# Softmax lead of two head groups, and a causal mask added by VectorE, in a two-layer decoder

**Profiler page.** The page is one execution under the profiler, slowest core; times in us unless marked ns, Lnnn a source line. Parts: engine busy times, 40 slices in busy tenths (PEclk is TensorE's granted clock), DMA queues, the critical chain, the costliest instruction groups (busy, mean ns, idle before and its releaser), DMA issues. The chain is left out here.

```text
span 1283.4 us, 27098 instructions
## 1 busy us (share of the span) xinstructions
PE 929.0 (72%) x8080; PEld 714.4 (56%) x8111; DVE 819.2 (64%) x2209; ACT 711.0 (55%) x2761; POOL 353.2 (28%) x786
## 2 busy tenths in 40 slices
PE   3999999983800000689967999999999877877673
PEld 3777777762400000578856777777777634444372
DVE  4455555545899978765664666666666548787535
ACT  2777776754400000322227899999898647777543
POOL 2123333320000200410000354444445345555400
PEclk8999999997755555699998999999999779899887
DMA  6400000001431130200000000000000000000001
GB/s 162 117 2 0 0 0 0 0 2 33 39 49 30 23 58 1 66 1 1 0 0 1 2 2 0 0 0 0 0 0 1 2 1 1 0 0 0 1 1 33
DMA packets 29850, 20.09 MB, mean 16 GB/s; under 512 B 6960, under 2 KB 28352, under 8 KB 29552
## 3 DMA queue, kind: packets, MB, share of 16 engines
q1 hardware_dynamic: 27648, 17.22, 7.0%
q10 hardware_dynamic: 2144, 2.18, 0.7%
HBM read 15.18 MB, written 4.21 MB: 15 GB/s over the span
## 5 line engine op out<-in xcount | busy, mean ns | idle before, releaser
L413 ACT ACTIVATE plain_prob<-plain_psc,plain_negmax 128x128 f32<-128x128 f32 x512 | 184.2, 400 | 0.0
L413 ACT ACTIVATION_READ_ACCUMULATOR plain_prob<-plain_psc,plain_negmax 128x1 f32 x512 | 123.0, 240 | 0.0
L961 PE MATMUL dtw_hi_bank<-const_f_sb,dtw_enter 16*128 16x16 f32 x2 | 0.6, 366 | 157.5 <-PEq L906 157.5
L451 DVE TENSOR_REDUCE plain_negmax<-plain_psc 128x4 f32<-128x512 f32 x128 | 87.9, 687 | 38.7 <-PE plain_psc L270 38.6
L628 ACT ACT_TABLE_LOAD x3 | 3.8, 1283 | 180.1 <-PEq L958 168.6
L333 PE MATMUL plain_ppt<-const_f_sb,plain_prob 128*128 128x128 f32 x512 | 80.0, 280 | 23.7 <-DVE plain_prob L443 23.3
L413 ACT ACTIVATE rope_prob<-rope_psc,rope_negmax 128x128 f32<-128x128 f32 x256 | 90.7, 378 | 5.5 <-DVE rope_negmax L451 5.5
L413 ACT ACTIVATE causal_prob<-causal_psc,causal_negmax 128x128 f32<-128x128 f32 x256 | 90.9, 381 | 1.6 <-DVE causal_negmax L451 1.6
L443 DVE TENSOR_TENSOR plain_prob<-plain_prob,plain_share 128x512 f32<-128x512 f32 x128 | 88.9, 695 | 4.4
L425 ACT ACTIVATE plain_probT<-plain_ppt 128x512 f32<-128x512 f32 x128 | 78.9, 617 | 23.0 <-PE plain_ppt L333 22.7
L961 PEld LDWEIGHTS dtw_hi_bank<-const_f_sb,dtw_enter 16*128 16x128 f32 x2 | 0.5, 308 | 157.6 <-issue 157.6
(11 more groups left out here) (389 smaller groups left out, 2613.1 us busy)
## 6 DMA issues: line engine op xcount, KB each, us to landing
raw_L_attn_w_qkv<-in_L_attn_w_qkv_dram SPq DMA_DIRECT2D x3, 512.0 KB, 11.3
w_L_ffn_c_fc<-in_L_ffn_c_fc_dram SPq DMA_DIRECT2D x1, 1536.0 KB, 7.2
w_L_attn_w_qkv<-in_L_attn_w_qkv_dram SPq DMA_DIRECT2D x1, 1536.0 KB, 6.5
dist_dram<-dtw_a SPq DMA_DIRECT2D x4, 256.0 KB, 2.3
out_dram<-x_all SPq DMA_DIRECT2D x1, 1024.0 KB, 5.1
cost_dram<-dtw_cost SPq DMA_DIRECT2D x3, 258.0 KB, 4.0
dtw_here<-cost_dram SPq DMA_DIRECT2D x3, 258.0 KB
dtw_above<-cost_dram SPq DMA_DIRECT2D x3, 258.0 KB
```

The source lines that it names most:

```text
L413: ins = act.activation(prob[ge % 2][:, n * P:(n + 1) * P], psc[ge % 4][:, n * P:(n + 1) * P], ACT.Exp, bias=negmax[:, ge % 4, n:n + 1], ac ...
L451: dve.tensor_reduce(negmax[:, gm % 4, :], psc[gm % 4][:, :].rearrange("p (h k) -> p h k", h=4), AX.X, ALU.max, negate=True).then_inc(max_r ...
L961: pe.matmul(hi_bank[:, 0:NB], enter[:, :], consts["ident"][0:NB, 0:NB], start=True, stop=True).then_inc(hi_made, 1)
```

**Starting point.**

- time before, median of 3: 1287.45 us (1287.3 to 1287.6)
- profiled execution, its own time: 1285.22 us
- its span in the trace: 1283.4 us
- busy: TensorE matmul, VectorE, ScalarE, GpSimd: 929.0, 819.2, 711.0, 353.2 us
- one 128 x 512 VectorE multiply, `plain_prob`: 695 ns, 128 of them
- one 128 x 512 row maximum, causal: 688 ns, 64 of them
- L264, the mask product, and L270, the scores: causal stage, from about 40 to about 290 us
- plain stage: from about 700 to about 1005 us

**Reference program.**

```python
sim = jnp.einsum('bhid,bhjd->bhij', q, k)
causal = jnp.triu(jnp.ones((n, n), dtype=bool), k=1)
sim = jnp.where(causal, mask_value, sim)
attn = jax.nn.softmax(sim, axis=-1)
out = jnp.einsum('bhij,bhjd->bhid', attn, v)
...
x = _layernorm(x + attn_out, axis=-1)
```

**Modification.** For "causal" and "plain" (`ahead = 2`) scores, maxima, exponentials and normalisations are each made one step or more earlier relative to the transposes: in step t TensorE makes the scores of t+4 and t+5, VectorE normalises t+1 and takes the maximum of t+3, ScalarE makes the exponentials of t+2. "rope" (`ahead = 1`) keeps its order. `prob` has four buffers in place of two, in all three kinds. For causal the mask product leaves TensorE: VectorE adds the mask to the scores from PSUM into the group's `prob` buffer, waits for its own result, takes the maximum there, and ScalarE reads that buffer in place of PSUM. The list `ITEMS` of the causal kind has a new order.

```diff
+    ahead = 1 if rope else 2
...
     elif G == 4:
-        ITEMS = [("q0", 0, 1), ("k0", 0, 1), ("v0", 1, 1), ("q1", 1, 1), ("y", 2, -1),
-                 ("k1", 3, 1), ("v1", 3, 1), ("xt", 3, 2)]
+        ITEMS = [("q1", 0, 1), ("k1", 1, 1), ("v0", 1, 1), ("xt", 1, 2), ("y", 2, -1),
+                 ("q0", 3, 2), ("k0", 3, 2), ("v1", 3, 1)]
...
-        prob = pair("prob", [P, SPAN])
+        prob = [sb(f"prob{i}", [P, SPAN]) for i in range(4)]
...
-                    wait(pe, prob_ready, t - 2)
+                    wait(pe, masked_ready if kind == "causal" else prob_ready, t - 2)
...
-                    causal = kind == "causal"
-                    if causal:
-                        for u in range(2):
-                            pe.matmul(banks[u][:, :], consts["ident_bf"], consts["mask_bf"], start=True,
-                                      stop=False, skip_group_check=True)
...
-                                           kT[p][r:r + dh, c * P:(c + 1) * P], start=not causal,
-                                           stop=True, skip_group_check=causal)
+                                           kT[p][r:r + dh, c * P:(c + 1) * P], start=True, stop=True)
...
-                        bs = b + (g + 2) // G
+                        gs = g + 2 * ahead
+                        bs = b + gs // G
                         if g % 2 == 0 and exists(bs):
-                            score_pair(bs, (g + 2) % G, (p + (g + 2) // G) % 2, t + 2)
+                            score_pair(bs, gs % G, (p + gs // G) % 2, t + 2 * ahead)
...
-                        be, ge = b + (g + 1) // G, (g + 1) % G
+                        be, ge = b + (g + ahead) // G, (g + ahead) % G
                         if exists(be):
-                            wait(act, max_ready, t + 2)
-
-                            wait(act, prob_turned, t)
+                            wait(act, max_ready, t + ahead + 1)
+
+                            wait(act, prob_turned, t + ahead - 3)
                             for n in range(4):
-                                ins = act.activation(prob[ge % 2][:, n * P:(n + 1) * P],
-                                                     psc[ge % 4][:, n * P:(n + 1) * P], ACT.Exp,
+                                ins = act.activation(prob[ge % 4][:, n * P:(n + 1) * P],
+                                                     (prob if kind == "causal" else psc)[ge % 4]
+                                                     [:, n * P:(n + 1) * P], ACT.Exp,
...
-                        if exists(b):
-
-                            wait(dve, prob_ready, t + 1)
...
+                        bn = b + (g + ahead - 1) // G
+                        if exists(bn):
+                            gn, tn = (g + ahead - 1) % G, t + ahead - 1
+                            wait(dve, prob_ready, tn + 1)
...
+                            gm, tm = (g + ahead + 1) % G, t + ahead + 1
+                            wait(dve, scores_made, tm + 1)
+
+                            wait(dve, prob_ready, tm - 3)
+                            scores = psc[gm % 4][:, :].rearrange("p (h k) -> p h k", h=4)
+                            if kind == "causal":
+                                wait(dve, prob_turned, tm - 3)
+                                masked = prob[gm % 4][:, :].rearrange("p (h k) -> p h k", h=4)
+                                dve.tensor_tensor(masked, scores,
+                                                  consts["mask"].rearrange("p (o k) -> p o k", o=1)
+                                                  .broadcast_to([P, 4, P]), op=ALU.add).then_inc(masked_ready, 1)
+                                wait_alone(dve, masked_ready, tm + 1, dve_spare)
+                                scores = masked
+                            dve.tensor_reduce(negmax[:, gm % 4, :], scores, AX.X, ALU.max, negate=True)\
+                               .then_inc(max_ready, 1)
```

More of the change, by code:

```diff
@@ L188, in attention_stage @@
         max_ready = sem("max_ready")
+        masked_ready = sem("masked_ready")
         prob_ready = sem("prob_ready")
@@ L333, in body @@
                                 mm = pe.transpose(ppt[:, n * P:(n + 1) * P],
-                                                  prob[g % 2][:, n * P:(n + 1) * P],
+                                                  prob[g % 4][:, n * P:(n + 1) * P],
                                                   consts["ident"])
@@ new lines, in body @@
+                        if exists(bn):
+                            gn, tn = (g + ahead - 1) % G, t + ahead - 1
+                            wait(dve, prob_ready, tn + 1)
+                            dve.reciprocal(share[:, gn % 4, :], total[:, gn % 4, :]).then_inc(share_ready, 1)
+                            wait(dve, share_ready, tn + 1)
+                            pr = prob[gn % 4][:, :].rearrange("p (h k) -> p h k", h=4)
+                            dve.tensor_tensor(pr, pr, spread(share[:, gn % 4, :], [P, 4, P]), op=ALU.mult)\
@@ L444, in body @@
                                .then_inc(norm_ready, 1)
-                        bm = b + (g + 2) // G
+                        bm = b + (g + ahead + 1) // G
                         if exists(bm):
[L447 to L453, removed]
+                            gm, tm = (g + ahead + 1) % G, t + ahead + 1
[12 more added lines that the diff above has]
+                               .then_inc(max_ready, 1)
```

**After the run.** The edit saved 2.5% of the run time.

The changed kernel took 1254.02 us (median of 4, 1249.4 to 1254.99) against 1287.38 us of the kernel before (median of 4): 33.4 us less. The ratio is 0.9746, with a 95% interval from 0.9723 to 0.977. The profiled execution took 1249.4 us, its span is 1247.5 us, 35.9 us less than before. It was the fastest of the four, so its trace shows a little more gain than the medians.

The account below looks back on a forecast made before the run. The prediction took TensorE to bound both changed stages. From 1287.45 us it took 15 us for causal and 13 us for plain and added 1 us of fill, giving about 1260 us, range 1249 to 1276.

Parts of the forecast that it names:

- TensorE sets the pace of both stages: Causal and plain stages: TensorE, busy 57.63 of 60 us in causal and 56.34 in plain, was taken to set the pace.
- The main cause: Plain stage: TensorE's transposes wait 14.0 us in 240 for normalised probabilities; one step more lead takes that wait away.
- Plain was worth at most 17.5 us: Plain stage of about 300 us: removing the wait gives at most 17.5 us; ScalarE, some 96% busy, keeps part; 13 counted.
- Causal was worth 15 us: Causal stage: the mask product leaving TensorE saves 0.46 us twice a block, 32 times, 15 us; VectorE's adds stay hidden.
- the 0.46 us gap: Causal stage: time between the end of the product with v and the first scores, taken as the mask product's cost.
- A longer fill was worth 1 us: Start of the stages: a longer fill was expected to cost perhaps 1 us.
- Rope unchanged: Rope stage: order kept, and four buffers in place of two should change nothing.
- The slower end: Causal stage: add and self-wait pace it, 64 adds at 0.69 us, giving 1304 us; slower by over 0.2% had 0.09.

**Why the prediction was right, and where it was off.**

The forecast was 1260 us, from 15 us in causal, 13 us in plain and 1 us of longer fill; the kernel took 1254.02 us. The direction held, and so did the two mechanisms, the mask product off TensorE and the wait off the plain stage. The terms were mis-sized, the plain one most, and the errors partly cancelled. A block ends with VectorE's add into `z`, and the distance between two such adds in the middle of a stage is called its period here. From its first to its last z the plain stage gave 28.4 us against the 13 counted, and the causal stage 15.2 against 15, while the longer starts of the two stages cost 7.8 us against 1.

*TensorE sets the pace of both stages.* It did in the main. Taking the stalls or the products from it shortened the block each time: by 1.53 us in plain, which is all that they cost, and by 0.71 us of 1.06 in causal, while VectorE took on 11 us of work in 60 without slowing the causal stage.

*The main cause: the wait of TensorE's transposes for the normalised probabilities leaves the plain stage.* This is shown. With the plain lead set back to one, and all else as changed, the kernel took 1275.8 us and the block 20.78 us as before; the changed kernel has 19.25 us. Beneath it lies the order in VectorE's program: twice a block a copy of the output bank to `oT`, which waits for the product with v, stands in front of the normalisation. With only this copy moved behind the next normalisation in the old kernel, no lead added, the block took 19.12 us and the kernel 1265.8 us. The prediction named the wait but not what made the normalisation late.

*Plain was worth at most 17.5 us, of which ScalarE would keep some; 13 us counted.* This is the step that was off. With its longer start taken off, the stage gave 23.8 us between these two traces. From its first work to its last z it took 348.9 and 350.4 us in the two traces with lead one and the copy in its old place (the kernel before, and the changed one with lead one in plain), and 325.1, 325.8 and 328.9 us in the three with lead two, so 20 to 25 us less. The estimate fell short in three places.

- The price of a stall was read from the idle time, 0.61 us. From start to start the projection and the transposes took 1.77 us with the stall and 1.00 without, so a stall costs 0.77. The difference is the 0.16 us by which the drawn duration of one group of matmuls overlaps the start of the next. The trace of the kernel before has the same pair without a stall, with starts at 871.07 and 872.06 us, so 0.99 us could have been read there. Two stalls a block at 0.77 make 1.54 us, and 1.53 was measured; the thirteen full periods of the stage gave 19.8 us. The Trainium skill, Perfetto Trace Analysis, section "Identifying the Most-Contended Engine", says that TensorE's busy time is a poor measure of nearness to the roofline because its instructions are pipelined; the rows here agree, with 188.4 us busy in 200 before for 2074 recorded matmuls and 199.9 us for 2240 after, 6% more busy time but 8% more matmuls.
- The end of the stage was left out. The last two blocks took 38.3 us before and 29.7 us after, 8.6 us less. Where the blocks run out, TensorE has fewer projections to fill a wait: in these two blocks of the kernel before it waited 5.1 us for the normalisation, in five waits, the longest 1.74 us; in the changed kernel it had no such wait. But about 2.6 of the 8.6 us are luck of one execution. Two other kernels with the same plain code (the mask back on TensorE; the causal stage back at lead one) took 13.7 and 13.6 us for the last block, and the changed kernel 11.1 us. The rows of the last block, first the changed kernel and then the one with causal back at lead one, differ in the granted clock, 1.00 and 0.70. They give the stretch, its us, the busy us (and number) of TensorE's matmuls and weight loads, VectorE, ScalarE and GpSimd, then the clock, DMA share and GB/s.

```profile
981.00:992.10 11.10, 7.21 (x85) 4.88 (x84) 5.55 (x15) 6.02 (x25) 7.01 (x17) 1.00 0.01 3
987.00:1000.60 13.60, 10.18 (x85) 7.03 (x84) 5.54 (x14) 6.01 (x25) 8.26 (x20) 0.70 0.01 2
```

  In the kernel before, and with lead one in plain, the last block had 0.70 and 0.69. At like clocks in it, the last two blocks took 38.3 and 36.7 us with lead one and 32.2 and 32.3 us with lead two, so the lead itself is worth 4 to 6 us there.
- ScalarE kept nothing that mattered: it is busy 57.76 us in 60, 96% as estimated, and TensorE is still without a recorded wait from 760 to 960 us. Being that full was no reason to give up a quarter of the gain.

*Causal was worth 15 us.* The mask products cost more from start to start than the 0.46 us gap: from the product with v to the scores it was 1.12 us with them (161.72 to 162.84) and is 0.59 us without, so 0.53 us twice a block, 1.06 us. But the block fell by 0.71 us only. Waits for the PSUM banks of the projections (`pmm`) grew in its place. Waits of the changed kernel, 100 to 250 us (us in total, times, longest):

```profile
PE causal_pmm L283 <- ACT causal_kT L372: 4.5, 10, 0.5
...
PEld causal_pmm L299 <- ACT causal_qT L372: 3.2, 10, 0.3
```

In each block TensorE waits 0.45 us for ScalarE to empty the bank of k before the transposes of x (before: 2.5 us in 9 waits, 0.28 each), and its weight load some 0.3 us for that of q before v. The first wait comes with the mask's removal, not with the new order: with VectorE adding the mask and the old order and lead one kept, it is 0.40 us and the block took 14.84 us, 0.86 less than before. The second is absent there and stands in both kernels with the new order, which came together with the lead of two. With the mask back on TensorE, lead two and the new order kept, the block took 15.81 us, so the mask was worth 0.82 us. The lead and the new order together cost 0.11 to 0.15 us a block.

That the causal stage gave just the 15 us counted, from its first to its last z, is luck. The thirteen full periods gave 9.7 us, and the last two blocks 5.5 us (21.4 before, 15.9 after), which the prediction did not have. In the three traces with lead two these two blocks took 15.1 to 15.9 us, at a granted clock of 1.00. In the three with lead one they took 21.4 us twice, at 0.92, and 23.6 us at 0.78, so the clock has a part in this too. Longer start, slower block and shorter end together, the lead and the order gained nothing: with the mask on TensorE the last z came at 290.7 us, before at 289.1. The gain of the stage is the mask's: with VectorE adding the mask, at lead one and in the old order, the last z came 9.9 us earlier than before, with the whole change 12.0 us.

*A longer fill was worth 1 us.* In causal it was 3.2 us, and of these 1.0 us came before TensorE's first work of the stage. With lead two, TensorE makes the scores of six groups and not four before the first transposes; the first z came at 67.1, 69.1 and 70.6 us in three traces with lead two, and at 63.9, 64.6 and 63.2 us with lead one. In plain it was 4.6 us, but the six traces do not show these as the lead's: the time from the first work to the first z goes with the clock.

| kernel | lead in plain | mean granted clock from first work to first z | us from first work to first z |
|---|---|---|---|
| before | 1 | 0.94 | 40.5 |
| before, copy to `oT` one step later | 1 | 0.94 | 39.0 |
| changed, lead one in plain | 1 | 0.85 | 43.7 |
| changed, mask on TensorE | 2 | 0.84 | 43.5 |
| changed | 2 | 0.82 | 45.1 |
| changed, causal at lead one and old order | 2 | 0.78 | 46.7 |

At clocks of 0.85 and 0.84 lead one and lead two took the same. Windows of 15 us from the stage's first work on, kernel before and then the changed one, in the columns above:

```profile
677.00:692.00 15.00, 12.01 (x86) 10.29 (x87) 3.03 (x7) 8.34 (x26) 2.82 (x9) 0.80 0.00 1
```
```profile
667.00:682.00 15.00, 13.46 (x69) 11.94 (x70) 2.76 (x5) 4.93 (x14) 1.13 (x4) 0.50 0.01 1
```

TensorE had been idle for 12.7 us in both. Before, the granted clock averaged 0.80 of full speed in this window; after, it stayed at 0.50, 1.2 GHz. In the same stretch of the stage the other two traces with lead two had 0.50 and 0.66, and the other two with lead one 0.67 and 0.84. So the lead may bear on when the clock rises, or it may be chance; these runs do not settle it.

*Rope unchanged.* It was: 151.7 us from its first to its last z before, 151.3 us after, with four buffers in place of two.

*The slower end.* That the adds would pace causal did not happen: they take 682 ns each, and the block fell even at lead one.

The Trainium skill, Perfetto Trace Analysis, section "Optimization Strategy", says that a gap which repeats on the engine that should be saturated can mean too few buffers. The traces do not bear that out here: in the plain stage four probability buffers in place of two left the block at 20.78 us at lead one, and two buffers with the copy moved gave 19.12 us.

**What to carry to other kernels.**

Price a stall from start to start, against a place in the same trace where the same pair of instructions has none, not from the idle time; and price the last blocks by themselves, since there is less other work to hide a wait. Before a difference at the start or end of a stage is put down to the change, compare the granted clocks there, in more than one trace. When a pipelined loop stalls at fixed steps, look at what stands in front of the late producer in its own engine's program: moving one copy behind it gave the plain stage as much as a deeper pipeline with two more buffers. A deeper lead has its own price in fill, and gives some of it back where the blocks run out.

**What the runs showed of the hardware.**

After 12.7 us of idleness, TensorE was held at 1.2 GHz for about 16 us in the changed kernel's plain stage, though it was busy 13.46 of the first 15 us. The kernel before had 2.4 GHz from about 6 us after the same point on. The mean clock of the first 15 us was 0.50 to 0.84 over the six traces, and the idleness before it 12.7 us in each.

ScalarE's exponentials took 392 ns each from `prob` in SBUF in the changed causal stage and 381 ns from PSUM before, and in a group of four they started 0.38 us apart (165.30 to 166.45 us) against 0.34 (167.03 to 168.06 us). So with the masked scores read from SBUF they were slower here, not faster. VectorE's maximum over 128 x 512 took 686 ns from SBUF and 688 ns from PSUM.
